# One core of Trainium2: lookup and mixture as two stages, and as one stream with a quarter of the weighting on GpSimd

## The edit

The two stages become `stream_stage`. Only three of the 17 lookup tiles (those of the first token tile, now 384 columns wide) are worked off ahead; the other 14 are issued between the chunks of the mixture, each for the token tile that comes next, at fixed chunk numbers (`due`). The gelu takes two chunks in one instruction, from a `p_h` of two banks, two such buffers; `p_w` has two buffers. The first chunk of each quad takes its weights no longer from a selector matmul: they are stored to DRAM in float32 (`wf`), a DMA of SyncE reads four rows and repeats them over the 128 partitions (`wb`, four buffers), and GpSimd makes the product. GpSimd also makes the normalized weights and both of their remainders; the parts are read as the upper halves of float32 values. One bank `p_c` takes the sums of both halves of the experts. The split of W1, b1 and b2 and the movement into `w1mov` go into `spikes_stage` (ScalarE, GpSimd and SyncE there), and those tables are loaded during the experts' stage. Buffers of the stream lie in the room of the expert weights.

```diff
-XW, XSTEP, NX = 436, 435, 5
+XTS = [0, 384, 832, 1280, 1728, 2176]
+XW = 448
+SPREAD = 2
-def spikes_stage(nc, sb, ps, sem, dram, const, hT, xn):
+def spikes_stage(nc, sb, ps, sem, dram, const, hT, xn, w1mov, b2p, sel):
...
+        @block.sync
...
+            sp.wait_ge(s_p2, 2)
+            for j in range(3):
+                sp.dma_start(dram["w1_parts"][j], w1p[j][:]).then_inc(s_part, 16)
...
+            sp.wait_ge(s_part, 96)
+            for r, j in enumerate(W_PART):
+                sp.dma_start(w1mov[16 * r:16 * r + 16],
+                             dram["w1_parts"][j].rearrange("(s q) u -> q s u", q=R)).then_inc(s_move, 16)
...
+            pool.wait_ge(s_p0, 3)
+            pool.tensor_tensor(w1[:], w1[:], w1p[0][:], ALU.subtract).then_inc(s_rest, 1)
...
+            pool.wait_ge(s_p1, 3)
+            pool.tensor_tensor(w1p[2][:], w1[:], w1p[1][:], ALU.subtract).then_inc(s_p2, 1)
...
+            act.copy(w1p[0][:], w1[:]).then_inc(s_p0, 1)
...
+            act.copy(w1p[1][:], w1[:]).then_inc(s_p1, 1)
...
-def lookup_stage(nc, sb, ps, sem, dram, const, xn, zmov, w1mov):
-def mixture_stage(nc, sb, ps, sem, dram, const, hT, zmov, w1mov, out):
+def stream_stage(nc, sb, ps, sem, dram, const, hT, xn, space, w1mov, b2p, sel, out):
+    NX = len(XTS) - 1
+    CH, NQ, NP = 16, SS * 4, SS * 8
+    NC = SS * 16
+    HB = 2 * SPREAD
+    PER = 4 - (SPREAD > 0)
...
+    AHEAD = [-(-XTS[t + 1] // 128) for t in range(NX)]
+    FIRST = AHEAD
+    COUNT = [AHEAD[t + 1] - AHEAD[t] for t in range(NX - 1)] + [0]
+    N0 = AHEAD[0]
+    SCORES, SCORES_COPY, MAX, MARK0, MARK1, DIFF, GAP = 21, 25, 24, 26, 28, 30, 10
+    EXP, MASK, MASK_GAP = 66, 66, 2
+    NORM, R1, R2, TA, CA, TB, CB, STORE = 70, 72, 74, 77, 81, 80, 84, 84
+    MIX, OUT0, OUT1, TAIL_GAP = 8, 12, 16, 2
...
+        zmov = [sb(st, f"st_zmov{j}", [KZ, SS, XW], BF16) for j in range(2)]
+        wts = sb(st, "st_wts", [96, NH, XW], BF16)
...
+        p_h = [ps(st, f"st_p_h{j}", [128, 2, 512]) for j in range(2)]
+        p_w = [ps(st, f"st_p_w{j}", [128, 512]) for j in range(2)]
+        p_c = ps(st, "st_p_c", [128, 512])
...
+        def by_dve(quad, x):
+            return PER * quad + x + 1 - (4 - PER)
+        def due(t, m, offset, gap=GAP):
+            k, r = divmod(m - offset, gap)
+            return FIRST[t] + k if r == 0 and 0 <= k < COUNT[t] else None
+            def store(i):
+                sp.wait_ge(s_cpb, i + 1)
+                tok = slice(128 * i, 128 * i + 128)
+                sp.dma_start(dram["wt"][:, HB:2 * SS, tok], wT[i % 2][:]).then_inc(s_kept[i % 2], 16)
+                if SPREAD:
+                    sp.dma_start(dram["wf"][:, tok], wfT[i % 2][:]).then_inc(s_kept[i % 2], 16)
+            def all_kept(count):
+                for j in range(2):
+                    sp.wait_ge(s_kept[j], STORES * ((count + 1 - j) // 2))
...
+            def spread(t, q):
+                at = NQ * t + q
+                if at >= 4:
+                    sp.wait_ge(s_hwp, at - 3)
+                row = 64 * (q // CH) + 4 * (q % CH)
+                sp.dma_start(wb[at % 4][:, 0:width(t)],
+                             dram["wf"][row:row + 4, cols(t)].unsqueeze(0).broadcast_to([HH, 4, width(t)])
+                             ).then_inc(s_wb[at % 4], 16)
...
+            for i in range(N0):
+                store(i)
+            all_kept(N0)
...
+            weights(0, 0)
+            weights(0, 1)
+            for t in range(NX):
+                for q in range(NQ):
+                    if SPREAD:
+                        spread(t, q)
...
+                    if t + 1 < NX and q == 7:
+                        if t:
+                            sp.wait_ge(s_g, NP * t)
+                        moving(t + 1)
+                    for m in range(4 * q, 4 * q + 4):
+                        i = due(t, m, STORE)
+                        if i is not None:
+                            store(i)
+                    if t + 1 < NX and q == NQ - 2:
+                        all_kept(AHEAD[t + 1])
+                        sp.wait_ge(s_quad, NQ * t + CH + 1)
+                        sp.wait_ge(s_pw, by_dve(NQ * t + CH - 1, 3))
+                        weights(t + 1, 0)
...
+            def difference(i):
+                top = best[i % 4]
+                pool.wait_ge(s_mark, i + 1)
+                pool.tensor_tensor(ex[i % 4][:], ex[i % 4][:], top[:, :, 0:1].broadcast_to([128, SS, M]), ALU.subtract)
+                pool.tensor_tensor(e4[i % 4][:], top[:, :, 0:4], top[:, :, 0:1].broadcast_to([128, SS, 4]),
+                                   ALU.subtract).then_inc(s_dif, 1)
+            def normalize(i):
+                pool.wait_ge(s_msk, i + 1)
+                if i >= 2:
+                    pool.wait_ge(s_tpb, i - 1)
+                d = den[i % 4][:].unsqueeze(2).broadcast_to([128, SS, M])
+                if SPREAD:
+                    pool.tensor_tensor(lead[i % 2][:, 0, :].rearrange("p (s m) -> p s m", m=M),
+                                       ex[i % 4][:, 0:SPREAD, :], d[:, 0:SPREAD], ALU.mult)
+                pool.tensor_tensor(tail[i % 2][:, :, 0, :].rearrange("p (s h) m -> p s h m", h=2),
+                                   ex[i % 4][:, SPREAD:SS, :].rearrange("p s (h m) -> p s h m", h=2),
+                                   d[:, SPREAD:SS].rearrange("p s (h m) -> p s h m", h=2),
+                                   ALU.mult).then_inc(s_nrm, 1)
...
+            def times(t, q):
+                at = NQ * t + q
+                pool.wait_ge(s_g, 2 * at + 1)
+                pool.wait_ge(s_wb[at % 4], 16 * (at // 4 + 1))
+                if at >= 2:
+                    pool.wait_ge(s_quad, at - 1)
+                pool.tensor_tensor(hw[4 * at % 8][:, 0:width(t)], g[2 * at % 3][:, 0, 0:width(t)],
+                                   wb[at % 4][:, 0:width(t)], ALU.mult).then_inc(s_hwp, 1)
...
+            for t in range(NX):
+                for m in range(NC):
+                    if m % 4 == 0 and SPREAD:
+                        times(t, m // 4)
+                    i = due(t, m, DIFF)
+                    if i is not None:
+                        difference(i)
...
+            def exponentials(i):
+                act.wait_ge(s_dif, i + 1)
+                act.activation(ex[i % 4][:], ex[i % 4][:], ACT.Exp)
+                act.activation(e4[i % 4][:], e4[i % 4][:], ACT.Exp).then_inc(s_ex, 1)
...
+            def gelu(t, r):
+                at = NP * t + r
+                act.wait_ge(s_ph, at + 1)
+                if at >= 3:
+                    quad, odd = divmod(at - 3, 2)
+                    act.wait_ge(s_hwd, by_dve(quad, 3 if odd else 1))
+                    if SPREAD and not odd:
+                        act.wait_ge(s_hwp, quad + 1)
+                act.activation(g[at % 3][:, :, 0:width(t)], p_h[at % 2][:, :, 0:width(t)],
+                               ACT.Gelu_apprx_tanh).then_inc(s_g, 1)
...
+                        if m == EXP:
+                            for k in range(COUNT[t]):
+                                exponentials(FIRST[t] + k)
...
+            def maxima(i):
+                dve.wait_ge(s_sc, i + 1)
...
+                for s in range(SS):
+                    ins = dve.max(best[i % 4][:, s, :], ex[i % 4][:, s, :])
+                ins.then_inc(s_max, 1)
...
+            def mask(i):
+                dve.wait_ge(s_ex, i + 1)
+                dve.tensor_reduce(den[i % 4][:], e4[i % 4][:], AX, ALU.add).then_inc(s_sum, 1)
+                dve.wait_ge(s_mark, i + 1)
+                dve.wait_ge(s_sum, i + 1)
+                dve.reciprocal(den[i % 4][:], den[i % 4][:])
+                dve.scalar_tensor_tensor(ex[i % 4][:], marks[i % 4][:], -BIG, ex[i % 4][:], ALU.is_equal,
+                                         ALU.mult).then_inc(s_msk, 1)
...
+            def times(t, m):
+                quad, x = NQ * t + m // 4, m % 4
+                at = NC * t + m
+                dve.wait_ge(s_g, at // 2 + 1)
+                dve.wait_ge(s_pw, by_dve(quad, x))
+                if quad >= 2:
+                    dve.wait_ge(s_quad, quad - 1)
+                dve.tensor_tensor(hw[at % 8][:, 0:width(t)], g[at // 2 % 3][:, m % 2, 0:width(t)],
+                                  p_w[(by_dve(quad, x) - 1) % 2][:, 0:width(t)], ALU.mult).then_inc(s_hwd, 1)
...
+            def flip_a(i, last):
+                pe.wait_ge(s_sc, last)
+                pe.wait_ge(s_r2, i + 1)
+                if i >= N0:
+                    pe.wait_ge(s_cpb, i)
+                flip(i, range(HB, HB + SS), HB).then_inc(s_tpa, 1)
+            def flip_b(i):
+                pe.wait_ge(s_cpa, i + 1)
+                mm = flip(i, range(HB + SS, 2 * SS), HB + SS)
+                if SPREAD:
+                    for a in range(3):
+                        mm = pe.matmul(bank(i)[:, 256:384], high(lead[i % 2][:, a, :]), ident_b[:],
+                                       start=(a == 0), stop=(a == 2))
+                mm.then_inc(s_tpb, 1)
+            def hidden(i):
```

(285 more changed lines are left out.)

435 lines of the change are left out of this document (176 added, 259 removed).

## The program it belongs to

```python
h = h + _L1_attn_ref(_layernorm(h), ...)      # spiking attention
xf = _layernorm(h)
z = jnp.einsum('nd,sdr->nsr', xf, P)
scores = jnp.einsum('nsr,smr->nsm', z, C)
topv, topi = jax.lax.top_k(scores, K)
w = jax.nn.softmax(topv, axis=-1)
hid = jax.nn.gelu(jnp.einsum('nsr,nskrh->nskh', z, W1[s, topi]) + b1[s, topi])
yl = jnp.einsum('nskh,nskhr->nskr', hid, W2[s, topi]) + b2[s, topi]
comb = jnp.einsum('nskr,nsk->nsr', yl, w).reshape(n, S * R)
out = jax.nn.gelu(comb @ G1 + g1b) @ G2 + g2b
h = h + out
```

## The kernel as it stood

| what | value |
|---|---|
| time, median of 3 runs | 1724.44 us (1721.32 to 1728.14) |
| profiled execution, its own time / its span | 1723.45 us / 1721.6 us |
| PE, DVE, ACT, POOL busy over the span | 1424.6, 899.5, 562.3, 306.6 us |
| first projection matmul of the lookup stage starts | 1115.51 us |
| first load of weights of the mixture stage issued | 1278.67 us |
| first matmul into `p_w` starts | 1287.17 us |
| granted clock, 1118 to 1278 us / 1300 to 1722 us | 0.65 / 1.00 |

### Its profile

How to read it: one execution, slowest core, us unless ns; L and a number is a source line. 1 busy time by engine, 2 the same in 40 slices (tenths; PEclk the granted TensorE clock), 3 DMA queues, 4 the chain that set the end, 5 groups by cost and what they waited for, 6 DMA issues and landing times. The chain is left out here.

```text
span 1721.6 us, 26407 instructions
## 1 busy us (share of the span) xinstructions
PE 1424.6 (83%) x9904; PEld 842.8 (49%) x9904; DVE 899.5 (52%) x2163; ACT 562.3 (33%) x1212; POOL 306.6 (18%) x362
## 2 busy tenths in 40 slices
PE   1988999998898768999993699743439999999998
PEld 1642677775576657877772255322323333333332
DVE  3333255555465211112212555488838878888886
ACT  0121333432220101111110100133437767676675
POOL 3610000002002663222221100214430000000000
PEclk9975589996799888999995599566659999999999
DMA  9300000000410334344441000078440000000000
GB/s 217 79 1 1 1 2 2 2 2 2 134 31 1 74 97 99 93 105 118 102 108 44 0 1 1 18 124 125 106 126 13 21 24 18 24 17 25 17 9 9
DMA packets 63241, 85.72 MB, mean 50 GB/s; under 512 B 33347, under 2 KB 51795, under 8 KB 61219
## 3 DMA queue, kind: packets, MB, share of 16 engines
q1 hardware_dynamic: 53261, 71.32, 17.6%
q0 software_dynamic: 8592, 8.65, 2.7%
q10 hardware_dynamic: 1260, 4.06, 1.0%
HBM read 65.37 MB, written 18.63 MB: 49 GB/s over the span
## 5 line engine op out<-in xcount | busy, mean ns | idle before, releaser
L1830 DVE TENSOR_TENSOR mx_hw<-mx_gelu,mx_p_w 128x436 f32<-128x436 f32 x640 | 346.9, 602 | 79.7 <-PE mx_p_w L1898 78.1
L1802 ACT ACTIVATE mx_gelu<-mx_p_h 128x436 f32<-128x436 f32 x640 | 292.5, 539 | 132.8 <-PE mx_p_h L1884 132.8
L1898 PE MATMUL mx_p_w<-mx_wts,mx_sel 96*128 96x436 bf16 x640 | 226.1, 353 | 6.3 <-DMA mx_wts<-wt 6.3
L1884 PE MATMUL mx_p_h<-zmov,w1mov 99*128 99x436 bf16 x640 | 225.0, 352 | 7.4 <-DVE mx_sel L1822 7.4
L1898 PEld LDWEIGHTS mx_p_w<-mx_wts,mx_sel 96*128 96x128 bf16 x640 | 62.3, 97 | 193.4 <-DVE mx_hw L1830 132.3
L1860 PE MATMUL mx_p_c<-mx_hw,mx_w 128*32 128x436 f32 x1280 | 149.9, 540 | 0.3 <-DVE mx_hw L1830 0.3
L1206 DVE TENSOR_TENSOR ex_hid<-ex_sg,ex_p_u 128x272 f32<-128x272 f32 x96 | 42.0, 438 | 175.4 <-ACT ex_sg L1195 175.4
L1243 PE MATMUL ex_p_y<-ex_w_d,ex_hid 128*91 128x192 f32 (+1 forms) x576 | 99.6, 333 | 31.8 <-DVE ex_yo L1211 16.5
L1236 PE MATMUL ex_p_g<-ex_xT,ex_w_gu 96*128 96x272 f32 x384 | 107.9, 405 | 8.8 <-issue 7.8
L1243 PEld LDWEIGHTS ex_p_y<-ex_w_d,ex_hid 128*91 128x91 f32 (+1 forms) x576 | 91.6, 161 | 41.2 <-DVE ex_hid L1206 22.2
L1173 POOL DMA_INDIRECT y<-ex_yo,index x48 | 72.3, 1507 | 201.8 <-DVEq L1214 151.4
(11 more groups left out here) (280 smaller groups left out, 2248.7 us busy)
## 6 DMA issues: line engine op xcount, KB each, us to landing
ex_w_gu<-in_we_gu SPq DMA_DIRECT2D x16, 1152.0 KB, 7.7
ex_w_d<-in_we_d SPq DMA_DIRECT2D x16, 576.0 KB, 9.1
mx_wts<-wt SPq DMA_DIRECT2D x40, 163.5 KB, 3.2
wt<-lk_wT SPq DMA_DIRECT2D x17, 384.0 KB, 5.3
zmov<-z_parts SPq DMA_DIRECT2D x6, 544.0 KB
w1mov<-w_parts SPq DMA_DIRECT2D x6, 512.0 KB
x<-in_pix ACTq DMA_DIRECT2D x2, 1080.0 KB, 30.6
x<-in_pix SPq DMA_DIRECT2D x2, 1080.0 KB, 35.1
```

Of the source, the lines that this page charges most:

```text
L1802: act.activation(g[m % CG][:], p_h[at % 3][:], ACT.Gelu_apprx_tanh).then_inc(s_g, 1)
L1830: dve.tensor_tensor(hw[m % 8][:], g[m % CG][:], p_w[at % 3][:], ALU.mult).then_inc(s_hw, 1)
L1884: pe.matmul(p_h[at % 3][:], w1mov[:, s, c * 128:(c + 1) * 128], zmov[:, s, cols(t)], start=True, stop=True).then_inc(s_ph, 1)
L1898: pe.matmul(p_w[at % 3][:], sel[:, c % 8, :], wts[:, 2 * s + c // 8, :], start=True, stop=True).then_inc(s_pw, 1)
```

## A guess before measuring

Two limits in turn: 172 us with no engine full before the first weighting matmul, then TensorE sets the end. Start, quad matmul, tiles and bursts: 1724 - 112 - 31 + 36 + 40 = 1657 us, range 1620 to 1705.

## Timing with the edit

Run time went down by 1.4%.

| | before | after |
|---|---|---|
| time, median of four runs each on one chip | 1726.29 us | 1700.44 us (1698.9 to 1707.35) |
| ratio, 95% interval | | 0.9861 (0.9824 to 0.9898) |
| span of the profiled execution | 1721.6 us | 1698.7 us |
| first projection matmul of the lookup | 1115.5 us | 1120.9 us |
| from there to the first weighting matmul (into `p_w`) | 164.7 us | 44.2 us |

The time is 1.4% shorter. The start gives 120.5 us, the stage ahead of it costs 5.4, and the stream costs 92.2 us more than the mixture alone did: 22.9 us less in the spans.

What follows compares the result with a forecast made beforehand.

Steps and rivals of the forecast that it cites:

- the start: From first lookup projection to first weighting matmul: 60 us with three tiles ahead, 112 us less than the 172 before.
- the quad: In the stream, one of eight bf16 matmuls of about 0.19 us leaves each quad: 31 us less over 160 quads.
- The tiles in the stream: Fourteen lookup tiles' scores and transposes come onto TensorE, about 2.6 us each at full clock: 36 us more, besides bursts.
- bursts and waits: In the stream, ScalarE's exponentials and table loads, eight maxima delaying products, SyncE's store waits before spreads: 40 us together.
- The strongest way to the other side: GpSimd's queued product holds the gelu buffers in most quads, 0.65 us stall each, clock drops: about 1740 us; slower 0.08.

## Review

### Why the prediction had the way right and the size wrong

The forecast was 1657 us, 67 us less than before; the kernel takes 1700.4 us, 24 to 26 less. The time lies in the given range of 1620 to 1705 us, near its slow end, and the gain is less than half of the one forecast.

**What made the kernel faster: the start.** The lookup ran ahead of the mixture with no engine full. From its first projection to the first weighting matmul (into `p_w`) 164.7 us passed before, 44.2 us after, now that 14 of its 17 tiles stand in the stream and W1 is moved during the spiking attention. The gain is 120.5 us. The forecast said 60 us after, and 112 us of gain from 172 before: that start was read from the second weighting matmul, at 1287.17 us, where the first is at 1280.25. How the gain divides between the tiles and the movement of W1 wasn't tried.

**The step that failed: the quad.** The forecast took one matmul of 0.19 us out of each quad of four chunks (2.47 us before), as TensorE was the full engine, and so booked 31 us less. The quad became longer, 2.70 us and 2.42 us in the narrower first token tile: 128 x 2.70 + 32 x 2.42 = 423 us against 160 x 2.47 = 395, 28 us more. That is 59 us off, more than the whole miss of 43 us. The other terms, measured: the tiles 6 us less than forecast, the start 8 us better, the stage ahead 5 us later, and what the stretch holds beyond its quads and tiles 6 us less (46 us before, 41 with the tiles left out): 59 - 6 - 8 + 5 - 6 = 44 us, against a miss of 43.

The cause is a loop between TensorE and VectorE that the change closes by going from three buffers of `p_w` to two. `p_w` is what TensorE writes a chunk's weights to and VectorE's product reads. Behind the sum of a quad (0.89 us) comes the `p_w` matmul of the second chunk (0.31), then with 0.08 between them VectorE's product (0.63), 0.05, and only then may the fourth chunk's `p_w` matmul (0.36) write the same buffer; two `p_h` matmuls (0.38) and the next sum follow. These make 2.70 us. The forecast compared the engines' busy times, 1.85 us of VectorE's products against TensorE's work, found VectorE below, and did not ask which product a matmul has to wait for. It also read four products before as 2.42 us of a quad, four times the 0.605 us of one; the records overlap, four cover 2.16 us (timeline of the kernel before), and VectorE was busy 342 of 422 us.

```profile
1600.12 2.16 DVE L1830 TENSOR_TENSOR mx_hw<-mx_gelu,mx_p_w 128x436 f32<-128x436 f32 x4 [0.31 <-PE mx_p_w L1898]
```

Three runs show the cause. With only the sum issued one chunk earlier, so that products run under it, the undisturbed quad took 2.33 us and the kernel 1674.6 us. With only the buffers of `p_w` cut from three to two, the kernel before took 1806.5 us against 1727.3, 2.98 us a quad. With the 14 lookup tiles left out of the stream the same move of the sum saved 57.4 us. None of the three edits touches GpSimd's product or its DMA, and the kernel before has neither.

The Trainium skill (PSUM — Partial Sum Buffer, section "PSUM: the matmul accumulator") gives eight banks of 2 KiB per partition. The allocations of the changed kernel agree: four banks for the paired hidden layer, two for `p_w`, one for the sums, one for the lookup tiles. Before, the eight were three for the hidden layer, three for `p_w` and two for the sums. So the gelu of two chunks in one instruction takes a fourth bank for the hidden layer where `p_w` lacks its third. It won little: ScalarE was busy with the gelus 292.5 us before and 284.3 after (pages of both kernels).

```profile
L1802 ACT ACTIVATE mx_gelu<-mx_p_h 128x436 f32<-128x436 f32 x640 | 292.5, 539 | 132.8 <-PE mx_p_h L1884 132.8
L1816 ACT ACTIVATE space<-st_p_h 128x896 f32<-128x896 f32 (+1 forms) x320 | 284.3, 896 | 175.7 <-PE st_p_h L2040 145.9
```

**The tiles in the stream** were put at 36 us of TensorE and 40 us of bursts and waits, 76 us. They cost 69.8 us, measured by leaving them out. That this is near the forecast is in part luck: with the quad's sum issued one chunk earlier, undisturbed quads take 2.33 us and 2.09 in the first token tile, as forecast, and there the tiles cost 101.3 us (1674.6 us with them, 1573.3 without; the second is one run on another chip). The forecast had both too small a quad and, for that quad, too small a price for the tiles; about 30 us of the two overlap. With the sum moved, the undisturbed quads are those forecast and the kernel still takes 18 us more than 1657.

The bursts are those that were named. In token tile 2 ScalarE (timeline: start, duration, engine) leaves its gelus for exponentials and two table loads, 5.3 us in all:

```profile
1431.63 1.28 ACT L1787 ACT_TABLE_LOAD   x1
1432.93 0.63 ACT L1787 ACTIVATE st_ex<-st_ex 128x512 f32<-128x512 f32 x1
...
1435.61 1.28 ACT L1816 ACT_TABLE_LOAD   x1
1436.90 3.35 ACT L1816 ACTIVATE space<-st_p_h 128x896 f32<-128x896 f32 x4
```

TensorE stands 3.25 us before its next `p_h` matmul at 1437.88 us; its granted clock is 1.00 from 1430 to 1437 us and 0.50 from 1440 to 1442. Late spreads of weights show on GpSimd, in the timeline of the same token tile:

```profile
1476.72 0.31 SPq L1618 DMA_DIRECT2D wt<-st_wT  x1
...
1477.72 1.62 SPq L1650 DMA_DIRECT2D space<-wf  x2
...
1480.60 1.30 SPq L1632 DMA_DIRECT2D st_wts<-wt  x3
...
1482.22 1.13 POOL L1746 TENSOR_TENSOR space<-space 128x448 f32<-128x448 f32 x1 [5.17 <-DMA space<-wf]
...
1482.43 3.19 SPq L1650 DMA_DIRECT2D space<-wf  x4
...
1487.47 1.13 POOL L1746 TENSOR_TENSOR space<-space 128x448 f32<-128x448 f32 x1 [2.83 <-DMA space<-wf]
```

SyncE issues the spread that the first of these products waits for at 1477.72 us, only behind the last tile's store. It then waits until the stores have landed and issues the next weights, and the next spread goes out at 1482.43; the second product waits for that one. TensorE stands 1.89 us before 1484.43, and its granted clock is 0.50 from 1484 to 1490 us, the lower of its two levels (1.2 GHz; 1.00 is 2.4 GHz).

**The strongest way to the other side**, GpSimd's product holding up most quads, did not happen. With GpSimd's product and its DMA in place and the sum moved, undisturbed quads take 2.33 us, and with all four products on VectorE the kernel takes 1769.7 us: with two buffers of `p_w` and this order the quarter on GpSimd is worth 69 us.

**Not forecast:** the stream starts 5.4 us later. In the spiking attention VectorE prepares scales while GpSimd now splits W1 (timeline of the changed kernel):

```profile
983.30 0.55 DVE L1383 TENSOR_TENSOR const_sk_row<-const_sk_row 96x384 f32<-96x384 f32 x1
983.38 4.39 POOL L1343 TENSOR_TENSOR const_w<-const_w,sk_w1p 128x2048 f32<-128x2048 f32 x1 [3.53 <-ACT b2p L1363]
983.89 4.29 DVE L1384 TENSOR_TENSOR const_sk_row<-const_sk_row 96x384 f32<-96x384 f32 x1
...
988.22 2.02 DVE L1385 TENSOR_TENSOR const_sk_row<-const_sk_row 96x384 f32<-96x384 f32 x1
988.68 1.14 POOL L1345 TENSOR_TENSOR const_b<-const_b,b2p 96x512 f32<-96x512 f32 x1
```

The instructions of 4.29 and 2.02 us took 0.55 us each before, 5.2 us less together; 0.2 us of the delay were there already. The first matmul of the spiking attention starts 5.4 us later, at 993.5 instead of 988.1 us.

### What to carry to other kernels

When a change takes a buffer away, write down the order of the engine's queue for one period and follow each wait through it. If a product has to start and end between two matmuls of one engine, its time is added to that engine's, however idle its own engine looks in the busy times. Before giving up the bank for other uses, try to place the longest independent piece of work (here the sum of 0.89 us) between the two matmuls that the product connects. And price extra work in a stream on the period that the stream will have: slack from one flaw pays for another, and taking one away can return less than it measures alone (26 us here, against 57).

### What the runs showed of the hardware

- A VectorE subtraction or product with both operands in SBUF took far longer while GpSimd read SBUF: 4.29 us in place of 0.55, ending 0.4 us after GpSimd's 4.39 us instruction did, and 2.02 us in place of 0.55, ending 0.4 us after GpSimd's 1.14 us instruction. VectorE's products with one operand in PSUM, beside GpSimd's products all through the stream, took 619 ns for 448 columns against 602 for 436 before, the same per column. The Trainium skill (SBUF — State Buffer, section "SBUF: two separate sides") states that a VectorE instruction with two SBUF inputs and a GpSimd instruction that reads SBUF hold a shared port pair exclusively, each for its whole length. These numbers agree with it; a run that keeps the two apart wasn't made.
- The switch of ScalarE's table in token tile 2 cost 1.28 us and nothing more that the timeline shows: the load started at 1431.63 us, the first exponential at 1432.93.
- Waits on TensorE in a stretch at clock 1.00 were followed by half of it: after a wait of 3.25 us the clock was 0.50 from 1440 to 1442 us, after one of 1.89 us 0.50 from 1484 to 1490. Over the stream the clock is 0.96, and with the lookup tiles left out it is 1.00 from 1177 to 1620 us.
